# Attention 1: some row maxima from a key-half difference, with ScalarE's positive part

**Profiler page.** The page is one execution under the profiler, slowest core; times in us unless marked ns, Lnnn a source line. Parts: engine busy times, 40 slices in busy tenths (PEclk is TensorE's granted clock), DMA queues, the critical chain, the costliest instruction groups (busy, mean ns, idle before and its releaser), DMA issues. The chain is left out here.

```text
span 1263.6 us, 25365 instructions; the slowest of 8 cores (1254.6 to 1263.6 us)
## 1 busy us (share of the span) xinstructions
PE 1192.9 (94%) x9724; PEld 522.5 (41%) x9724; DVE 886.1 (70%) x2154; ACT 739.4 (59%) x1025; POOL 856.7 (68%) x598
## 2 busy tenths in 40 slices
PE   4799989999999999999999999999998998988897
PEld 3344444444444444444444444444443334111243
DVE  5776767777777777777777777777737886678245
ACT  3655555555666555555655555665466753567586
POOL 3388786877777787766777777677445762994076
PEclk9799999999999999999999999999998999789999
DMA  8000000000000000000000000000000002220000
GB/s 253 20 10 13 15 10 10 10 10 10 18 10 10 10 2 2 2 2 1 2 1 2 2 1 1 2 1 1 2 1 1 1 1 100 58 60 9 1 1 9
DMA packets 11371, 21.22 MB, mean 17 GB/s; under 512 B 1116, under 2 KB 5468, under 8 KB 10996
## 3 DMA queue, kind: packets, MB, share of 16 engines
q1 hardware_dynamic: 10212, 19.08, 5.0%
q10 hardware_dynamic: 1040, 0.52, 0.2%
HBM read 19.34 MB, written 0.26 MB: 16 GB/s over the span
## 5 line engine op out<-in xcount | busy, mean ns | idle before, releaser
L1140 POOL TENSOR_TENSOR total<-total,probs 128x1024 f32<-128x1024 f32 (+3 forms) x279 | 456.9, 1638 | 20.7 <-POOL total L1140 0.4
L984 ACT ACTIVATE probs<-pair_banks 128x1024 f32<-128x1024 f32 (+3 forms) x352 | 268.4, 794 | 197.0 <-PE pair_banks L825 133.7
L1272 DVE CUSTOM_DVE_ANT_0 masked<-pair_banks,consts_sb 128x256 bf16<-128x256 f32 (+3 forms) x512 | 220.2, 487 | 74.4 <-PE pair_banks L865 74.4
L836 PE MATMUL o<-probs,values 128*64 128x512 f32 (+3 forms) x1408 | 255.5, 488 | 0.0
L1140 POOL TENSOR_TENSOR total<-probs 128x1024 f32<-128x1024 f32 x31 | 73.2, 2360 | 197.5 <-ACT probs L984 197.5
L1275 DVE TENSOR_REDUCE maxima<-pair_banks 128x2 f32<-128x1024 f32 x128 | 152.6, 1214 | 36.9 <-PE pair_banks L865 36.7
L1710 POOL TENSOR_TENSOR hidden_low<-active,hidden_high 128x512 f16<-128x512 f32 x100 | 116.5, 1171 | 77.6 <-ACT hidden_high L1677 72.3
L836 PEld LDWEIGHTS o<-probs,values 128*64 128x64 f32 x1408 | 82.4, 136 | 112.6 <-issue 111.7
L808 PE MATMUL pair_banks<-q_high,k_high 64*128 64x512 f16 (+3 forms) x768 | 126.9, 327 | 1.6 <-DVEq L1263 1.1
L812 PE MATMUL pair_banks<-q_low,k_high 64*128 64x512 f16 (+3 forms) x768 | 125.2, 323 | 0.0
L810 PE MATMUL pair_banks<-q_high,k_low 64*128 64x512 f16 (+3 forms) x768 | 125.1, 323 | 0.0
(11 more groups left out here) (353 smaller groups left out, 2356.5 us busy)
## 6 DMA issues: line engine op xcount, KB each, us to landing
w_raw<-in_w SPq DMA_DIRECT2D x16, 256.0 KB, 2.7
mlp_raw<-in_up SPq DMA_DIRECT2D x9, 256.0 KB, 2.7
mlp_raw<-in_down SPq DMA_DIRECT2D x9, 256.0 KB, 2.7
xT<-in_xT SPq DMA_DIRECT2D x1, 2048.0 KB, 13.3
w_qkv_raw<-in_w_qkv SPq DMA_DIRECT2D x3, 512.0 KB, 12.1
tokens<-in_L_attn_x SPq DMA_DIRECT2D x3, 512.0 KB, 12.2
rope_sb<-in_rope SPq DMA_DIRECT2D x1, 1536.0 KB, 6.5
wmod<-in_wmod SPq DMA_DIRECT2D x1, 768.0 KB, 10.2
```

Source lines behind the costliest of these rows:

```text
L836: pe.matmul(o_psum[DH0 * s:DH0 * (s + 1), c, q0 - c * CHUNK:q0 - c * CHUNK + n], v[i % 2][:, j, s, :], probs_of(i, u)[:, s, :], start=(j = ...
L984: nc.scalar.activation(probs_of(i, u), src[:, :, 0:unit(u)[3]], ACT.Exp, scale=SCALE).then_inc(probs_ready, 1)
L1140: nc.gpsimd.tensor_tensor(acc, so_far, probs_of(i, u), ALU.add).then_inc(added, 1)
L1272: nc.vector.tensor_tensor_reduce(masked[turn.bank][:, s, here], src[:, s, here], const(chip, "mask_strip")[:, CHUNK - n:], 1.0, LOWEST, AL ...
```

**Timings so far.**

| | us |
|---|---|
| median of 3 runs | 1266.92 (1266.41 to 1277.28) |
| profiled execution | 1265.44; span of its slowest core 1263.6 |
| attention 1, maxima of quad 0 | about 1070 to 1092 |
| attention 1, maxima of quads 1 to 3 beside the steps | about 1092 to 1168 |
| attention 1, last steps, no maxima left | about 1168 to 1186 |

**Task.**

```python
q = q.reshape(b, s, H, HD).transpose(0, 2, 1, 3)      # H = 16, HD = 8
k, v = ...
q = q * cos_pos + _rotate_half_interleaved(q) * sin_pos
k = k * cos_pos + _rotate_half_interleaved(k) * sin_pos
scores = jnp.einsum('bhqd,bhkd->bhqk', q, k) / jnp.sqrt(HD)
probs = jax.nn.softmax(scores, axis=-1)
ctx = jnp.einsum('bhqk,bhkd->bhqd', probs, v)
```

**Modification.** In the odd ones of the 8 maxima steps of quads 1 to 3 (these are the steps with even t) the four jobs of before, which were both key halves of heads 0 and 1, become: the difference scores of head 0, head 1 half 0, head 0 half 0, head 1 half 1. ScalarE takes the positive part of the first between its two exponentials; VectorE takes head 0's maximum with one instruction that adds it to the scores of half 0. The difference job takes one of the three small banks in its turn, and ScalarE frees it. VectorE makes the key difference of each quad ahead of that quad's first maximum. The even maxima steps do heads 2 and 3 as before, with four plain reductions.

```diff
 def maxima_jobs1(g, m):
     if g:
-        return [("max", g, j, m // OWN_CHUNKS, m % OWN_CHUNKS) for j in (2, 3, 0, 1)]
-    return [x for j, k in PAIRED[2 * m:2 * m + 2] for x in (("apart", j, k), ("max", 0, j, k, 0))]
+        k = m // 2
+        if m % 2:
+            return [("apart", g, 0, k), ("max", g, 1, k, 0), ("max", g, 0, k, 0), ("max", g, 1, k, 1)]
+        return [("max", g, j, k, c) for c in range(OWN_CHUNKS) for j in (2, 3)]
+    return [x for j, k in PAIRED[2 * m:2 * m + 2] for x in (("apart", 0, j, k), ("max", 0, j, k, 0))]
...
         for x in order:
-            if x[0] == "apart":
+            if x[0] == "apart" and x[1] == 0:
                 bank = SMALL_BANKS + self.aparts.index(x) % APART_BANKS
             else:
                 bank = small % SMALL_BANKS
...
-        apart = sb("keys_apart", [P, CHUNK], F16)
+        apart = [sb(f"keys_apart{v}", [P, CHUNK], F16) for v in range(2)]
...
+                    _, g, j, k = x
+
+                    pe.wait_ge(apart_ready, g + 1)
+                    ins = pe.matmul(out, xq[g][ROWS1[j], k * P:(k + 1) * P], apart[g % 2][ROWS1[j], :], start=True, stop=True, tile_position=(32 * j, 0))
...
-                    elif x[0] == "apart":
+                    elif x[0] == "apart" and not attending(t):
                         above(x)
                 for half in range(2 if attending(t) else 0):
+                    for x in steps[t]:
+                        if x[0] == "apart" and half == 1:
+                            above(x)
...
-                if g:
+                if ("apart", g, j, k) not in number:
                     nc.vector.tensor_reduce(maxima[g % 2][:, j, k, c:c + 1], banks[bank], AX_X, ALU.max).then_inc(small_free[bank], 1)
                     return
...
+            def keys_apart(g):
+
+                dve.wait_ge(spread_ready, spreads.index(("xk", g, 1)) + 1)
+                nc.vector.tensor_tensor(apart[g % 2][:], xk[g][:, CHUNK:], xk[g][:, 0:CHUNK], ALU.subtract).then_inc(apart_ready, 1)
+
+            for v in range(2):
+                nc.vector.memset(maxima[v][:], LOWEST).then_inc(maxima_clear, 1)
+            keys_apart(0)
...
                     if x[0] == "max":
+                        if x[1] and x == ("max", x[1], 2, 0, 0):
+                            keys_apart(x[1])
                         largest(x)
```

More of the change, by code:

```diff
@@ L2112, in run_job @@
                 elif x[0] == "apart":
-                    _, j, k = x
-                    pe.wait_ge(apart_ready, 1)
-                    ins = pe.matmul(out, xq[0][ROWS1[j], k * P:(k + 1) * P], apart[ROWS1[j], :], start=True, stop=True, tile_position=(32 * j, 0))
+                    _, g, j, k = x
+                    pe.wait_ge(apart_ready, g + 1)
+                    ins = pe.matmul(out, xq[g][ROWS1[j], k * P:(k + 1) * P], apart[g % 2][ROWS1[j], :], start=True, stop=True, tile_position=(32 * j, 0))
                 else:
@@ L2207, in above @@
                 if m >= OTHERS:
-                    _, j, k = aparts[m - OTHERS]
-                    taken(act, ("max", 0, j, k, 0))
+                    _, g, j, k = aparts[m - OTHERS]
+                    taken(act, ("max", g, j, k, 0))
                 act.wait_ge(job_ready, number[x] + 1)
@@ L2278, in largest @@
                 dve.wait_ge(job_ready, number[x] + 1)
-                if g:
+                if ("apart", g, j, k) not in number:
                     nc.vector.tensor_reduce(maxima[g % 2][:, j, k, c:c + 1], banks[bank], AX_X, ALU.max).then_inc(small_free[bank], 1)
                     return
-                m = PAIRED.index((j, k))
+                m = aparts.index(("apart", g, j, k))
                 if m >= 2:
-                    taken(dve, ("max", 0, *PAIRED[m - 2], 0))
+                    taken(dve, ("max", *aparts[m - 2][1:], 0))
                 dve.wait_ge(other_ready, m + 1)
@@ L2291, in quad_top @@
             def quad_top(g):
-                for x in [x for x in number if x[0] == "max" and x[1] == g][-SMALL_BANKS:]:
+                for x in [x for x in number if x[0] == "max" and x[1] == g][-SMALL_BANKS - 2:]:
                     taken(dve, x)
@@ L2300, in quad_top @@
                 nc.vector.tensor_scalar(out, top[:].unsqueeze(3), -1.0 / SH, None, ALU.mult).then_inc(minus_ready, 1)
[L2302 to L2307, removed]
+            def keys_apart(g):
[4 more added lines that the diff above has]
+            keys_apart(0)
+            dve.wait_ge(maxima_clear, 2)
             for t in range(FIRST_STEP, QUADS * STEPS1 + 1):
```

**Predicted.** VectorE's four reductions and TensorE's chain behind the first bank were taken to bind the 2.55 us step alike; 5.6 + 5.4 - 1.4 = 9.6 us took 1266.9 to about 1276.5, predicted as 1277 us, range 1268 to 1285.

**After the run.** The kernel now needs 1.7% more time.

The changed kernel is slower: 1.0167 times the time of the kernel before, 95% interval 1.0093 to 1.024, about 21 us; the executions compared took 1282.5, 1288.6 and 1298.5 us. The forecast was 1277 us, range 1268 to 1285. In three of the six executions of the changed kernel, the profiled one among them, the cores of a die were disturbed (lower granted clock, longer time), so these are not compared, and rows of after are read from the undisturbed cores 4 to 7, mostly from core 6, and are set against core 6 of before.

The account below looks back on a forecast made before the run.

Parts of the forecast that it names:

- VectorE's saved reduction: Every second maxima step: one of four reductions leaves VectorE, 0.62 us, 12 times, but the step stays bound by TensorE's chain.
- the bank's wait: Last maxima matmul of a step reuses its first job's bank; scores follow 1.31 us behind, a chain binding like four reductions.
- plain steps: Six changed steps without a spread job copy: last matmul 0.93 us later, nothing regained in the step between, 5.6 us together.
- those with a spread job: Four changed steps where ScalarE also copies a spread job first: last matmul 1.4 us later, 5.4 us together.
- nothing at half clock: Two changed steps at half clock, where TensorE is busy all the time, were said to lose nothing.
- 1.4 us back: VectorE's new slack hides two context copies and part of the quad turns: 1.4 us regained, two key differences already counted.
- the clock, a term put at nothing: Longer TensorE pauses could keep its clock at half level longer; said without a size and not in the sum.

**Why the prediction was wrong.**

**The main cause.** The change makes TensorE, which works in order, wait for ScalarE. The last maxima matmul of every second step needs the PSUM bank of the difference scores, and ScalarE frees it only behind the first exponential and the positive part. At full clock that step takes 3.39 us instead of 2.55; over the stage (first to last exponential of this attention) about 10 us. The pauses of 1.2 to 1.3 us also leave TensorE less busy near the turns between quads, its clock falls to half there (granted clock 0.50, the lower of its two levels) more often and for longer, and that makes up most of the rest of the 21 us. Put into the kernel before with all its old work, an extra positive part alone cost nothing (0.9964, interval 0.9915 to 1.0014); with TensorE's fourth job waiting for it the kernel was 1.16% slower (0.42 to 1.9%), and its pair of steps at full clock grew from 5.26 to 6.30 us, where the changed kernel's takes 6.27. With four idle matmuls put into each pause of the changed kernel it was only 0.38% behind the kernel before (-0.05 to 0.8%), not 1.67%.

**Right: VectorE's saved reduction buys nothing.** The forecast said that the bank's wait and the reductions bind alike, so that taking one reduction away leaves the step to the wait. After the change VectorE idles 0.25, 0.83 and 0.39 us in a pair of steps, and the pair takes 5.94 us instead of 5.10.

**Near, in part by luck: the size of the wait.** It was put at 0.93 us for plain steps, 1.4 us for those with a spread job, nothing at half clock and 1.4 us back: 9.6 us. On a typical core the pairs of steps grew by 0.7 to 1.0 us, by 1.0 to 1.2 us where spread jobs come ahead of a step (less than the 1.4 forecast), and by 0.1 and 0.4 us in the first two: 12.6 us in all, of which the pair with the second clock fall has 3.6. With the 1.0 us of its like at the turn before in its place, the wait is worth 10.1 us. The terms were less exact than the sum: the six plain pairs grew by 5.1 us (5.6 forecast), the four with spread jobs by 4.4 (5.4), the two at half clock by 0.5 (nothing), and these growths already hold what came back, where the forecast took off 1.4 us besides; the misses cancel. The forecast also let the last matmul start 0.10 us later than its own rows add up to: 1149.18, 0.97 and 0.59 make 1150.74 and not 1150.84, so its terms were 0.83 and 1.29 us and its sum 8.7 us. The step measured agrees with the shorter one: 1.56 us from the exponential to the matmul, and 0.84 us more than before.

**Wrong: the clock, a term put at nothing.** That longer pauses could keep the clock low was a side sentence with no term in the sum; the range ended at 1285 us. But the clock, once back at full, fell anew near a turn: some 2.5 us on the typical core (3.6 less 1.0), and much more on single ones. Core 4 had half clock for another 24 us, and its stage was 105.1 us instead of 98.8. The kernel's time is that of the slowest of eight cores, so the unluckiest core's clock belongs in the sum: the slowest core took 10, 14 and 25 us more than the median core in the three executions compared, 16.4 us on average, and 9.6 us on average in 22 of the kernel before. The median core itself went from 1259.2 to 1271.7 us. These 12.5 and 6.8 us make 19 of the about 21. With the pauses filled by idle matmuls the steps kept their length, no core had a long fall in the profile, and the slowest core was 2.2 us above the median core. The Trainium skill, "TensorE: Matmul & The Clock Gate", section "What's actually happening", says that the gate follows how busy TensorE has been recently. By that rule the trace agrees in direction: on the same core the least busy 4 us around the second turn were 2.88 us busy before, at full clock, and the 4 us ahead of the fall after the change 2.46 us. It does not agree in order of size: that core was busy only 2.14 us in the 4 us from 1112.2 after the change, ahead of the first turn, and kept full clock.

**The rivals.** That the added work costs by its amount (positive part, new VectorE instruction, key differences) fell. With the positive part moved ahead of the first exponential and all the work kept, the kernel took 1.0023 of the time before (0.9979 to 1.0068), with the pair of steps at 5.22 us, and where the clock did not fall again the stage took 87.0 us, before 86.2 to 86.9. It gained nothing either: there ScalarE first waits 0.79 us for the difference scores. That the new sorting of jobs costs (two heads against both key halves in a step, before four heads against one) fell with the kernel before and one added wait: it kept the old sorting, and its plain pairs took 5.98 us, the changed kernel's 5.95. A table load takes 1.28 us in these traces (one stands ahead of the first exponential of the stage); between the exponential and the positive part there is none. The Trainium skill, "ScalarE: Activation LUTs", section "Table sets: the hidden batching unit", says that cheap functions such as relu are in every set. The trace agrees: the positive part starts 0.92 us after the exponential of 1.02 us.

**What stays open.** Why the clock falls on some cores and not on others, in full. With the positive part ahead of the first exponential it still fell on six of eight cores, although TensorE's wait in the step was only 0.49 us. At the turn itself TensorE stood 1.42 to 1.50 us on these six and 0.58 us on the two others, because VectorE's small instructions there, the key difference of the new quad among them, took up to 1.4 us in place of 0.4. In the kernel before with the extra positive part and no wait it fell late on one core, behind a pause of 1.09 us at the turn (0.53 us on most of the others), and in the kernel before itself on one core, behind 1.16 us (0.71 us on most), but not on another behind 1.05 us. So the wait makes the falls more frequent; it is not their only cause, and the pause at the turn goes along with them. That this pause causes them was not tested. Each of these counts comes from one profile.

**What to carry to other kernels.**

In an engine that works in order, look, for each buffer of a ring, at who frees it and what stands ahead of that in the freeing engine's order, before moving work to an idle engine: idle time there is only free for work that nobody waits for. A saved instruction on an engine that ties with a chain of waits saves nothing, and a longer chain costs in full. Where TensorE's clock is near its edge, add the clock of the unluckiest core to the sum: new pauses cost once in the step and can cost again in the clock. Work added where the pipeline turns from one group to the next lengthens the pause there, even if its amount is small.

**What the runs showed of the hardware that was not expected.**

With pauses of TensorE of at most 1.3 us, one in about 6 us, its granted clock still went from full to half ahead of a turn of quads, on one core after 25 us of the stage (first to last exponential) and on three after about 53. With the pauses filled the early fall was on none of eight cores, and the late one took 3.4 us on each. At half clock the pair of steps in the kernel with the added wait took 8.7 us instead of 6.3. Once down, the clock stayed at half for 7 us on some cores and 24 us on another, with TensorE busy 3.15 to 4.00 us of each 4, and for 34 us on three cores with the positive part put ahead of the first exponential.

VectorE's two small instructions at a turn have no fixed length. With the positive part put ahead of the first exponential, quad_top (which puts a quad's maxima together) and the key difference took 0.27 and 0.42 us on the two cores whose clock did not fall. On five of the six others they took 0.68 to 0.76 and 0.84 us, with quad_top ending at most 0.05 us behind the end of a GpSimd instruction (TENSOR_TENSOR), and on the sixth the key difference took 1.41 us. An extra ScalarE instruction of 0.62 us in an idle time of 0.61 us per step cost nothing measurable.
